# Keys projected one tile ahead, two normalisations folded into one, and expert weights turned later, in a four-layer transformer kernel

## The edit

- A new program, wide_attention, runs the wide attention. Keys and values of tile n+2 are projected and kept while queries and scores of n+1 and the output of n are made; the input is turned at n+3. The turned input has two buffers, XT2. TensorE turns the probabilities of n between query pieces 2 and 3, with the key projection behind it; the scores of n+1 come after the values of n, the turn of the keys last. On VectorE the sum of the exponentials stands behind the finishing of tile n.
- statistics_twice replaces two statistics and the write of XIN between them: the second normalisation is folded into one factor, (var*(1+1e-5) + 1e-10)^-0.5, applied to X. GpSimd writes XIN, which the attention's end adds to. VectorE no longer waits for the constants ahead of its first statistics.
- The expert weights are turned on TensorE and ScalarE behind the logits of the routing: 16 turns ahead of count0, 8 turns between count0 and find_pairs. Two small tables move to another place in the same buffer.

```diff
+def wide_attention(m, a):
...
+        def step(n, u, on):            # TensorE
+            if on[1]: project_q(n + 1, 1 - u, (1, 2))
+            if on[0]: turn_probs(n)
+            if on[2]: project_kv(n + 2, u)
+            if on[1]: project_q(n + 1, 1 - u, (3, 4))
+            if on[3]: turn_input(n + 3, 1 - u)
+            if on[0]: values(n, u, on[1])
+            if on[1]: scores(n + 1)
+            if on[0]: output(n)
+            if on[2]: turn_keys(n + 2)
...
+        def step(n, u, on):            # VectorE
+            if on[3]: a.normalise(v, own, n + 3, 1 - u)
+            if on[1]: query pieces 1 to 4 of n + 1
+            if on[2]: kv["dve"](...); kv["dve_after"](...)      # keys of n + 2
+            if on[1]: mask, max, subtract of n + 1
+            if on[0]: a.finish(v, own, n); bn_stats
+            if on[1]: sum and reciprocal of n + 1
...
+        def statistics_twice(ready=False):
...
+                v.tensor_scalar(m.rr[:, :], m.mv[:, :, 1], 1.0 + 1e-5, 1e-10, ALU.mult, ALU.add).then_inc(s_var, 1)
+                v.tensor_scalar(m.rstd[:, :], m.mv[:, :, 1], 1e-5, None, ALU.add).then_inc(s_var, 1)
+                v.wait_ge(s_rstd, k - 1)
...
+                g.tensor_tensor(m.rr[:, :], m.rr[:, :], m.mhalf[:, :], ALU.pow).then_inc(s_rstd, 1)
+                g.tensor_tensor(m.rstd[:, :], m.rstd[:, :], m.mhalf[:, :], ALU.pow).then_inc(s_rstd, 1)
+                g.tensor_tensor(y3, x3, m.mv[:, :, 0:1].to_broadcast([P, NT, D]), ALU.subtract).then_inc(s_xin, 1)
+                g.tensor_tensor(y3, y3, m.rstd[:, :].unsqueeze(2).to_broadcast([P, NT, D]), ALU.mult).then_inc(s_xin, 1)
...
-        statistics(X, m.mv, m.rstd, 1e-5)
-        norm_to_xin()
-        statistics(XIN, m.mv, m.rstd, 1e-5)
+        statistics_twice()
...
-        for first, dst in ((AT_W1, w1T), (AT_W3, w3T)):
-            for e in range(E):
-                turn([QALL[0:KF, first + CF * e + c, :] for c in range(CF)], ...)
+        def turn_up_weights():         # the same loop, and turn_down_weights likewise
...
-        statistics(X, m.mv, m.rstd, 1e-5, ready=True)
-        norm_to_xin()
-        statistics(XIN, m.mv, m.rstd, 1e-5, rms=True)
+        statistics_twice(ready=True)
...
+        turn_up_weights()
         prog["pe"].append(count0)
+        turn_down_weights()
         prog["pe"].append(find_pairs)
+        kept_weights()
```

More of the change, by code:

```diff
@@ L407, in attention, with bk, steps, one @@
     return programs, counts
+def wide_attention(m, a):
+    ev = m.ev
+    used = ["xn", "x_turned", "xT", "scores", "shifted", "exped", "rinv", "probs", "p_turned", "pT", "pv", "oT", "out", "done"]
+    used += ["piece%d" % j for j in range(5)] + ["kept%d" % j for j in range(5)] + list(a.extra)
+    kv, queries = a.pieces[0], dict(enumerate(a.pieces))
+    banks = [m.PS[:, 512:1024]] + [m.RING[:, (j % 2) * 512:(j % 2) * 512 + 512] for j in range(4)]
+    PSv = m.PS[:, 0:512].rearrange("q (c p k) -> q c p k", c=4, p=2)
+    Pv = m.PROB[:, 0:512].rearrange("q (c p k) -> q c p k", c=4, p=2)
+    mx = m.mx[:, 0:8].rearrange("q (c p) -> q c p", p=2)
+    rs = m.rs[:, 0:8].rearrange("q (c p) -> q c p", p=2)
+    LEAD = 3
+    def bk(ap):
+        return ap.unsqueeze(3).to_broadcast([128, 4, 2, S])
+    def steps(eng, own, step):
+        def one(n, u, inside):
+            step(n, u, [inside or 0 <= n + k < NT for k in range(LEAD + 1)])
+            if own:
+                own.restart()
+        first, rounds = 2, (NT - LEAD - 2) // 2
+        for n in range(-LEAD, first):
+            one(n, n % 2, False)
+        with eng.Fori(0, rounds) as i:
+            for k in range(2):
+                one(2 * i + first + k, k, True)
+        for n in range(first + 2 * rounds, NT):
+            one(n, n % 2, False)
+    def pe(p):
+        def turn_input(t, w):
+            p.wait_ge(ev["xn"].sem, ev["xn"].base + t + 1)
+            if some(t):
+                p.wait_ge(ev["xT"].sem, ev["xT"].base + t)
+            p.transpose(m.TPS[:, 0:128], m.xn[:, w, :], m.ident[:, :]).then_inc(ev["x_turned"].sem, 1)
+        def project_kv(t, w):
+            p.wait_ge(ev["xT"].sem, ev["xT"].base + t + 1)
+            if some(t):
+                p.wait_ge(ev["kept0"].sem, ev["kept0"].base + t)
+            kv["pe"](p, banks[0], t, w).then_inc(ev["piece0"].sem, 1)
+        def project_q(t, w, pieces):
+            for j in pieces:
+                if j > 2:
+                    p.wait_ge(ev["kept%d" % (j - 2)].sem, ev["kept%d" % (j - 2)].base + t + 1)
+                elif some(t - 1):
+                    p.wait_ge(ev["oT"].sem, ev["oT"].base + 2 * (t - 1))
+                queries[j]["pe"](p, banks[j], t, w).then_inc(ev["piece%d" % j].sem, 1)
+        def turn_probs(t):
+            p.wait_ge(ev["probs"].sem, ev["probs"].base + t + 1)
+            if some(t):
+                p.wait_ge(ev["pT"].sem, ev["pT"].base + t)
+            for c in range(4):
+                ins = p.transpose(m.PTP[:, c * 128:(c + 1) * 128], m.PROB[:, c * 128:(c + 1) * 128], m.ident[:, :])
+            ins.then_inc(ev["p_turned"].sem, 1)
+        def turn_keys(t):
+            p.wait_ge(ev["knat"].sem, ev["knat"].base + t + 1)
+            if some(t):
+                p.wait_ge(ev["kT"].sem, ev["kT"].base + t)
+            for g in range(2):
+                ins = p.transpose(m.PTP[:, 512 + g * 128:640 + g * 128], m.KN[:, g * 128:(g + 1) * 128], m.ident[:, :])
+            ins.then_inc(ev["k_turned"].sem, 1)
+        def scores(t):
+            for w in a.q_ready:
+                p.wait_ge(ev[w].sem, ev[w].base + t + 1)
+            if some(t):
+                p.wait_ge(ev["shifted"].sem, ev["shifted"].base + t)
+            m.hold(p)
+            for c in range(4):
+                for b in range(2):
+                    ins = p.matmul(m.PS[:, (2 * c + b) * 64:(2 * c + b) * 64 + 64], m.QW[:, (4 * b + c) * P:(4 * b + c + 1) * P],
+                                   m.KT[:, c // 2, 64 * b:64 * b + 64], start=True, stop=True)
+            ins.then_inc(ev["scores"].sem, 1)
+        def values(t, u, next_too):
+            p.wait_ge(ev["pT"].sem, ev["pT"].base + t + 1)
+            p.wait_ge(ev["kept0"].sem, ev["kept0"].base + t + 1)
+            if next_too:
+                for j in (3, 4):
+                    p.wait_ge(ev["kept%d" % j].sem, ev["kept%d" % j].base + t + 2)
+            if some(t):
+                p.wait_ge(ev["oT"].sem, ev["oT"].base + 2 * t)
+            m.hold(p)
+            for k in range(2):
+                r = slice(64 * k, 64 * k + 64)
+                for g in range(2):
+                    ins = p.matmul(m.RING[:, k * 512 + g * 256:k * 512 + g * 256 + 256], m.VW[r, u, g, :],
+                                   m.PT[r, 2 * g:2 * g + 2, :], start=True, stop=True)
+                ins.then_inc(ev["pv"].sem, 1)
+        def output(t):
+            if some(t):
+                p.wait_ge(ev["done"].sem, ev["done"].base + t)
+            p.wait_ge(ev["oT"].sem, ev["oT"].base + 2 * t + 2)
+            for c in range(8):
+                ins = p.matmul(m.OPS[:, 0:128], m.OT[:, c, :], a.w_out[:, c, :], start=(c == 0), stop=(c == 7))
+            ins.then_inc(ev["out"].sem, 1)
+        def step(n, u, on):
+            if on[1]:
+                project_q(n + 1, 1 - u, (1, 2))
+            if on[0]:
+                turn_probs(n)
+            if on[2]:
+                project_kv(n + 2, u)
+            if on[1]:
+                project_q(n + 1, 1 - u, (3, 4))
+            if on[3]:
+                turn_input(n + 3, 1 - u)
+            if on[0]:
+                values(n, u, on[1])
+            if on[1]:
+                scores(n + 1)
+            if on[0]:
+                output(n)
+            if on[2]:
+                turn_keys(n + 2)
+        steps(p, None, step)
+    def act(s):
+        def step(n, u, on):
+            if on[0]:
+                s.wait_ge(ev["p_turned"].sem, ev["p_turned"].base + n + 1)
+                s.activation(m.PT[:, 0:4, :], m.PTP[:, 0:512].rearrange("p (c q) -> p c q", c=4), ACT.Copy)\
+                    .then_inc(ev["pT"].sem, 1)
+            if on[3]:
+                s.wait_ge(ev["x_turned"].sem, ev["x_turned"].base + n + 4)
+                s.activation(m.XT2[:, 1 - u, :], m.TPS[:, 0:128], ACT.Identity, scale=a.x_gain).then_inc(ev["xT"].sem, 1)
+            if on[0]:
+                for k in range(2):
+                    s.wait_ge(ev["pv"].sem, ev["pv"].base + 2 * n + k + 1)
+                    s.activation(m.OT[:, :, 64 * k:64 * k + 64],
+                                 m.RING[:, k * 512:k * 512 + 512].rearrange("p (c q) -> p c q", c=8), ACT.Copy)\
+                        .then_inc(ev["oT"].sem, 1)
+            if on[2]:
+                s.wait_ge(ev["k_turned"].sem, ev["k_turned"].base + n + 3)
+                s.activation(m.KT[:, 0:2, :], m.PTP[:, 512:768].rearrange("p (g k) -> p g k", g=2), ACT.Copy)\
+                    .then_inc(ev["kT"].sem, 1)
+            if on[1]:
```

(142 more changed lines are left out.)

3 lines of the change are left out of this document (2 added, 1 removed).

## The computation

```python
x = x + tanh(g_xattn[0]) * L0_xattn(layernorm(x), ...)
x = x + tanh(g_ffn[0])   * L0_ffn(layernorm(x), ...)
...                                   # layers 1 to 3

def layernorm(x): return (x - mean) / sqrt(var + 1e-5)

def L0_xattn(x, ...):                 # inside: parallel_block
    h = layer_norm(x, gamma)          # a second normalisation of the same rows
    fused = h @ W_fused               # q, k, v, feed-forward
    y = x + attention(q, k, v) @ W_attn_out + swiglu(ff) @ W_ff_out
    return cross_attention(y, context, ...)

def L0_ffn(x, ...):
    xn = rms(x, g1)                   # again a second normalisation
    q, k, v = xn @ qgroup(w_q).T, xn @ qgroup(w_k).T, xn @ qgroup(w_v).T
    k = rope(qgroup(k)); q = rope(q); v = qgroup(v)     # 8 query heads, 2 key heads of 128
    h = x + softmax_causal(q @ k.T / sqrt(128)) @ v @ qgroup(w_o).T
    hn = rms(h, g2)
    rw = top2(softmax(hn @ w_gate.T))                   # 8 experts
    return h + sum_e rw[:, e] * (silu(hn @ qgroup(w1[e]).T) * (hn @ qgroup(w3[e]).T)) @ qgroup(w2[e]).T
```

## The kernel as it stood

| what | value |
|---|---|
| median of three runs | 2388.5 us |
| profiled execution, its own time | 2387.37 us |
| its span in the trace | 2385.1 us |
| mean granted TensorE clock | 0.837 of full speed |
| TensorE / VectorE / ScalarE / GpSimd busy | 1731.9 / 1381.1 / 832.5 / 457.9 us |
| stretch 655.0 to 676.2 us (one tile of the wide attention): TensorE / VectorE / ScalarE / GpSimd busy | 13.87 / 13.84 / 3.06 / 3.57 us |
| stretch 855 to 880 us (routing): TensorE / VectorE / ScalarE busy | 10.07 / 15.89 / 3.06 us |
| data moved by DMA in the first and the second fortieth of the span (59.6 us each) | 222 and 29 GB/s |

### One profiled run, no edit

How to read it: one execution, slowest core, us unless ns; L and a number is a source line. 1 busy time by engine, 2 the same in 40 slices (tenths; PEclk the granted TensorE clock), 3 DMA queues, 4 the chain that set the end, 5 groups by cost and what they waited for, 6 DMA issues and landing times.

```text
span 2385.1 us, 38931 instructions
## 1 busy us (share of the span) xinstructions
PE 1731.9 (73%) x14741; PEld 1379.3 (58%) x14901; DVE 1381.1 (58%) x3035; ACT 832.5 (35%) x1650; POOL 457.9 (19%) x349
## 2 busy tenths in 40 slices
PE   3997677777667638949982848498888878759933
PEld 3886566655555536737762636276666656547722
DVE  5887677846666653346665056535553454547765
ACT  1543333331111103436650246244434444314412
POOL 1111111111111135611111623311110111012100
PEclk9998777777887858979995969699888889869956
DMA  9100000020000011120006110000000000000000
GB/s 222 29 0 0 2 0 0 1 71 0 0 0 0 0 33 38 44 82 7 6 2 121 39 48 9 1 1 0 0 0 0 0 0 0 1 7 9 4 0 18
DMA packets 74534, 47.41 MB, mean 20 GB/s; under 512 B 21655, under 2 KB 68583, under 8 KB 74183
## 3 DMA queue, kind: packets, MB, share of 16 engines
q1 hardware_dynamic: 70407, 38.37, 6.6%
q0 software_dynamic: 4032, 7.74, 1.5%
HBM read 39.08 MB, written 9.11 MB: 20 GB/s over the span
## 4 chain that ended last, share of the span: by engine, by line
PE 48%; DVE 30%; ACT 9%; issue 7%; POOL 3%; DVEq 1%; DMA 1%; SPq 1%; ACTq 0%; POOLq 0%
PE PS L2375 5%; PE RING L2375 4%; PE RING L913 3%; PE PTP L2375 3%; PE TPS L2375 3%; PE PS L191 2%; DVE rs L361 2%; PE RING L235 2%; PE OPS L252 2%; ACT work_arena L322 2%; PE OPS L2375 2%; PE OPS L1726 1%; PE RING L2774 1%; PE RING L474 1%; DVE work_arena L352 1%
## 5 line engine op out<-in xcount | busy, mean ns | idle before, releaser
L391 POOL TENSOR_TENSOR work_arena<-work_arena,rs 128x1024 f32<-128x1024 f32 (+1 forms) x64 | 109.2, 1706 | 754.4 <-DVE rs L368 582.2
L252 PE MATMUL OPS<-arena_b,work_arena 128*128 128x128 f32 x896 | 139.4, 322 | 22.3 <-ACT work_arena L306 22.3
L252 PEld LDWEIGHTS OPS<-arena_b,work_arena 128*128 128x128 f32 x896 | 129.3, 231 | 43.2 <-ACT work_arena L306 30.0
L2706 POOL TENSOR_TENSOR arena_b<-work_arena,arena_b 128x256 f32<-128x256 f32 x64 | 54.9, 884 | 477.6 <-ACT work_arena L2517 477.6
L913 PE MATMUL RING<-xT,arena_b 128*128 128x128 f32 x1024 | 138.4, 293 | 4.8 <-ACT xT L283 3.6
L913 PEld LDWEIGHTS RING<-xT,arena_b 128*128 128x128 f32 x1024 | 131.4, 208 | 8.7 <-ACT xT L283 5.4
L361 DVE TENSOR_REDUCE rs<-work_arena 128x16 f32<-128x1024 f32 (+1 forms) x64 | 69.5, 1086 | 79.3 <-ACT work_arena L322 79.3
L322 ACT ACTIVATE work_arena<-work_arena 128x1024 f32<-128x1024 f32 (+1 forms) x64 | 60.8, 950 | 136.3 <-DVE work_arena L352 133.4
L297 ACT ACTIVATE work_arena<-PTP 128x1024 f32<-128x1024 f32 (+1 forms) x64 | 58.7, 917 | 139.0 <-PE PTP L171 139.0
L146 PE MATMUL TPS<-table_ident,xn 128*128 128x128 f32 x64 | 22.0, 343 | 111.8 <-DVE xn L895 83.0
L913 PEld LDWEIGHTS RING<-xT,arena_a 128*128 128x128 f32 x512 | 75.7, 229 | 42.2 <-DVE work_arena L1222 25.6
(11 more groups left out here) (528 smaller groups left out, 4558.5 us busy)
## 6 DMA issues: line engine op xcount, KB each, us to landing
arena_a<-in_L_ffn_w SPq DMA_DIRECT2D x2, 1792.0 KB, 20.4
cx<-in_ctx SPq DMA_DIRECT2D x48, 64.0 KB, 1.8
expert_rows<-in_const_zeros SPq DMA_DIRECT2D x1, 2048.0 KB, 17.2
arena_b<-in_L_ffn_experts_inter SPq DMA_DIRECT2D x1, 2048.0 KB, 10.2
rows_by_token<-work_arena SPq DMA_DIRECT2D x2, 1024.0 KB, 5.1
work_arena<-pair_rows SPq DMA_DIRECT2D x8, 256.0 KB, 4.8
arena_a<-in_L_ffn_experts_out SPq DMA_DIRECT2D x8, 256.0 KB, 4.5
work_arena<-expert_rows SPq DMA_DIRECT2D x8, 256.0 KB, 4.5
```

The lines of the kernel that those rows point to most:

```text
L252: ins = p.matmul(m.OPS[:, 0:128], l, r, start=(k == 0), stop=(k == len(mats) - 1))
L391: g.tensor_tensor(Pv, Pv, bk(rs), ALU.mult).then_inc(ev["probs"].sem, 1)
L2706: q.tensor_tensor(y.MH[:, 1, c, :], y.HG[:, c, :], y.MK[:, 1, c, :], ALU.mult)\
```

## Timing with the edit

Run time went down by 2.8%.

The changed kernel takes 2322.9 us (median of four runs, 2312.98 to 2325.9) against 2388.1 us before: ratio 0.9718, 95% interval 0.9693 to 0.9744, so 65 us faster. Run once more, unedited, it took 2321.4 us. The profiled execution took 2312.98 us, the quickest of its four; its span is 2311.2 us.

The account below looks back on a forecast made before the run. No engine is full in the wide attention, where VectorE and TensorE take turns; after the change VectorE sets the period, about 17.3 us a tile. Gains 44 + 17 + 4 - 1 = 64 us, so 2325 us, range 2302 to 2352.

Parts of the forecast that it names:

- The wide attention: Layer 0's feed-forward block: keys one tile ahead remove VectorE's wait for scores; tile about 17.3 us from 20.4, 44 us gained.
- The new wait: Wide attention, each tile: VectorE waits 2.5 us because TensorE turns probabilities and projects next keys before query pieces 3 and 4.
- The opening of the wide attention: First transpose, at 507.15 us behind all weight turns, starts at 490.2 us with the rotated query weights: 17 us gained.
- The start of the kernel: First normalised tile at about 21 us, from 33.77; layer 0's loads end near 68 us, so 4 of some 12 remain.
- The turned weights beside the routing: Sixteen expert-weight turns, 10 us, fit on TensorE beside VectorE's ranking, free from about 868 to 879 us: 1 us lost.

## Review

### Why the prediction was right

The forecast was 2325 us and the kernel took 2322.9: 65 us faster, where 64 had been summed. The main cause is the wide attention of layer 0's feed-forward block, in which the keys are now projected and kept one tile ahead: 46 of the 65 us.

**The wide attention: right, in mechanism and size.** The step said that VectorE and TensorE took turns, VectorE idling some 5 us a tile until the key turn and the scores were through, and that a tile would take 17.3 us instead of 20.4, worth 44 us. The wait for the scores fell from 72.5 to 3.5 us over the stage, a tile takes 17.1 us, the stage 293.9 us instead of 340.2: 46 us. With the old order alone put back, the stage took 339.2 us and the kernel 2372.8. The 13.84 us of VectorE's work that the step took for a tile were read over 21.2 us, a little more than one tile; over the whole stage that work is 13.4 us a tile before (214.7 / 16) and 13.8 after (220.5 / 16), so the figure held by chance.

**The new wait: right in size and in its steps, but the clock was left out.** The forecast gave 2.5 us a tile to VectorE's wait for the third of the four query pieces, because TensorE, in order, turns the probabilities and projects the keys first. The wait is 2.56 and 1.17 us in two neighbouring tiles, and the chain that ended last goes through just these steps. The forecast set TensorE's part at one price, 3.5 us; from the first transpose to the third piece it took 3.9 us in one tile and 2.4 in the next. The transposes and the key projection among it took 2.6 us at a granted clock of 0.50 and 1.4 at 1.00. The Trainium skill, page "TensorE: Matmul & The Clock Gate", part 1, describes two states of TensorE's clock, the lower one the default and again after idle time; the stretches at 0.50 and 1.00 agree with the two states.

The clock is also why a shorter chain gains nothing. With the key projection moved behind the pieces the kernel took 2325 us, and with the probabilities moved behind as well 2329. TensorE idles some 2 us in every tile of the kernel as changed ahead of the key turn, and 0.7 to 1.8 us ahead of the probabilities, and part of what follows runs at half clock. With the keys moved, that fell on the query pieces themselves: 3.61 us in place of 2; in the tile before, in which they ran at full clock, the wait was 0.59 us. That the idle time is what lowers the clock was not tested by a run that takes it away.

**The opening of the wide attention: right in size, with one of its two causes not named.** The step said that with the expert weights moved the first transpose would come when the rotated query weights stand, 17 us sooner. It came 17.5 us sooner, right behind the rotation. But it took two parts of the change together: with the weights turned in front again the opening took 24.8 us, no better than before the change, and with the old normalisations it took 18.9, as TensorE then waited for the normalised tile; both together make 7.3. That second release could be seen: in the trace of the kernel before, VectorE began this tile only at 500.87 us, 10.7 us behind the rotated weights. An estimate that adds up what each gives alone would have found 6 us.

**The start of the kernel: right.** The step said that of some 12 us only 4 would remain, since the third tile waits for all weights of layer 0, which land near 68 us. The first normalised tile came 16.6 us sooner, at 17.2 us where 21 had been estimated, and VectorE then stood 8.69 us until the weights landed at 67 us: 4.6 us gained, and 4.5 lost when the old normalisation was put back.

**The turned weights beside the routing: 1 us forecast, no cost seen.** In the trace routing is 1.1 us longer than before the change, but not by the turns: without them it took 52.1 us, with them 51.9, and in the other kernels that have them 49.9 to 52.0. What moves it by 2 us is not known.

**What the sum did not hold.** The cross-attention, whose code is not changed, was 9 us quicker in the two profiled executions of this kernel, at a granted clock of 0.77 instead of 0.73, for a reason that stays open; the other executions were 4 to 13 us slower than the profiled one beside them, so it may not be in the median at all, which no trace shows. The 1,490 us behind the routing were 2 to 6 us slower, which is not explained either. And GpSimd's writing of XIN beside the first keys, a price of the folded normalisation, held VectorE for 3.1 us in the wide attention; the forecast put it at nothing. The parts that were forecast make 67 us in the trace (46.3 + 17.5 + 4.6 - 1.1), each within 2.3 us of its term; less the 2.2 us that the code behind was slower they are 65, the difference of the medians. That 64 and 65 are so alike is therefore a little luck: two small misses cancel.

### What to carry to other kernels

Where two engines of equal load take turns in every tile, look for the work of one that needs nothing from this tile, and move it a tile ahead: here the wait for the scores went from 72.5 to 3.5 us. That row is the most that can be gained, and not the gain: 46 us were, as a new wait for the query pieces took 16 back and VectorE's own work grew by 6. Ask of every speed-up at an opening which other release stands next: the normalisation gained 16.6 us and the loads gave back 12. And when an engine still idles once in each tile, a reorder of what it does next may only choose which matmuls run at the lower clock: two such reorders here took 2325 and 2329 us against 2321 to 2323.

### What the runs showed of the hardware that was not expected

A VectorE instruction can stand still until a GpSimd instruction ends. In the kernel after, GpSimd writes XIN beside the first keys; timeline:

```profile
481.11 3.61 POOL L1118 TENSOR_TENSOR XIN<-XIN,rstd 128x2048 f32<-128x2048 f32 x1
481.23 0.18 DVE L1487 RECIPROCAL qp<-qp 128x4 f32<-128x4 f32 x1
481.44 3.30 DVE L1489 TENSOR_TENSOR qp<-qp 128x4 f32<-128x4 f32 x1
```

The product of two 128x4 operands, 0.16 us in every undisturbed tile, took 3.30 us and ended with GpSimd's instruction (481.11 + 3.61 = 484.72); the reciprocal beside it, with one operand, was not held. The held product lies on the chain that ended last. The Trainium skill, page "SBUF — State Buffer", section "Who interferes with whom", states that a VectorE instruction with two inputs in SBUF contends with a GpSimd instruction that reads SBUF, and that the ports they share are an exclusive lock; these rows agree. With the expert weights turned ahead of the wide attention again, GpSimd was done before the first keys came, that product took 0.16 us, and the stage 289.1 us instead of 293.9; 3.1 of the 4.8 us are that one product.

A like standstill comes in most tiles, where the normalisation of a tile meets GpSimd's product with the reciprocals: 0.75 us on average, up to 1.13 where they start together, ending with GpSimd's instruction, against 0.34 where it starts ahead of it. The normalisation reads one tensor and two columns of scalars, so the sentence on two inputs does not cover it.

What TensorE did before one stretch at half clock, in the kernel with the keys projected behind query pieces 3 and 4: it idled 2.35 us, worked 2.2 us, idled 2.57 us, turned the probabilities in 0.66 us, still as at full clock, and then made the pieces at 0.50. A tile earlier it had idled 2.25 and 1.05 us, and made them at 1.00.
